# The mixing product of two-adapter groups from stacked high and low parts: two fp32r products per tile in place of one fp32 product

## The chip, the cores and the metric

The kernel runs on one core of a Trainium2 chip. The metric is device time in microseconds (us); lower is better. A profiled execution gives a trace of every instruction of the core's engines: TensorE (PE, with its weight loads PEld), VectorE (DVE), ScalarE (ACT), GpSimd (POOL) and SyncE (SP, which here only issues transfers).

## The reference

Two blocks with residual connections work on 128 sequences of 32 tokens and 512 features. The first block picks one of eight 512x512 matrices per sequence and adds a low-rank Fourier update. The second block is the one the change touches:

```python
def _L1_cond_ref(x, W_gate, ..., lora_indices, layer_idx):       # gated FFN, width F = 1376
    def lora_add(base, inp, A, B):                               # rank 16, one of 16 adapters per sequence
        ...
        return base + jnp.einsum('bor,bnr->bno', Bb, t) * SCALE
    ...
def _L1_ffn_ref(x, W, b, A, Bm, Wr):
    base_out = jnp.einsum('bsi,oi->bso', x, W) + b
    gates = jax.nn.softmax(jnp.einsum('bsi,ei->bse', x, Wr), axis=-1)        # 4 experts
    proj_r = jnp.einsum('bsi,eri->bser', x, A)                               # rank 8
    lora_out = jnp.einsum('bser,eor->bseo', proj_r, Bm)
    return base_out + jnp.einsum('bse,bseo->bso', gates * SCALE, lora_out)
...
x = x + _L1_ffn_ref(_L1_cond_ref(x, ...), ...)
```

## The kernel before

After a preparation (the second layer's weights are folded into the down projection, sequences are sorted by adapter, the first block is applied) the kernel works through 16 groups of 8 sequences, 256 tokens each, as two tiles (u = 0, 1) of 128 tokens. Within a group the width F is cut into 11 blocks (f = 0 to 10). A number x is kept as a high part rounded to fp32r and a low part x - high, and a large product is made of three fp32r products (high with high, high with low, low with high).

**TensorE's order** is written out by hand and unrolled over all groups. In step f it does `base` (L734: 24 products of 256 columns, gate and up projections of block f), `lora_b` (L772: adapter products, ending the block), at some steps one part of `post` for the group before, and `down` (L792) of block f - 2. Steps 0 and 1 of the next group are woven into the end of a group. `PE_POST` puts the parts at steps 2, 3, 5 and 6. `by_kind` (L727) branches in a register at run time: a group whose two halves use one adapter each (a pair) takes shorter tables.

**`post(h, at)`**, once per group h while group h + 1 runs, makes the last mix. `keep_sums` (L1492) on VectorE at f = 0 writes the masked rank-16 sums of `down` to `comb` (two instructions of 64 columns) and adds the down projection to `xo`. Then TensorE transposes `comb` (part 0, f = 2), ScalarE copies it to `td_t`, TensorE multiplies it with the router columns of `b2` (part 1, f = 3), VectorE and ScalarE make the softmax (parts 2 to 4), TensorE transposes `comb` again (part 4, f = 5), ScalarE copies it to `comb_t`, and part 5 at f = 6 is the **mixing product**: `comb_t` (97 rows: 64 of the two times four adapters, 32 of the experts, one of ones for the bias) times `b2` (97 x 512), in fp32, one per tile. Part 6 at f = 7 adds it to `xo`, which SyncE stores.

**VectorE in one step** runs the part of `post` that `DVE_POST` names, then `split_b` (L1439), which makes `b_x` of block f + 1 for `lora_b`, then waits for ScalarE's Silu of block f (L1100), multiplies (L1530), makes the low parts of the down adapters (`w2_lo`) and of the activations (`act_lo`). At f = 0 `keep_sums` follows `act_lo`, so `b_x` of block 2 comes behind it. ScalarE's step is alike: `b_hi`, Silu, `w2_hi`, `act_hi`, and its part of `post`. Both run groups 1 to 14 in a loop of two groups.

**SyncE** issues all loads; `load_b2` (L428) brings the rows of `b2` for the 8 sequences, `b2_loaded` counts them.

Of the kernel before, what the change touches and what calls it, by code (L numbers as in the profile page):

```python
# [32 lines left out]
P = 128  # L33
# [3 lines left out]
E1, R1 = 4, 8  # L37
# [19 lines left out]
CW = DR + E1 * R1 + 1  # L57
# [7 lines left out]
PE_POST, ACT_POST, DVE_POST = {2: 0, 3: 1, 5: 4, 6: 5}, {2: 0, 4: 3, 5: 4}, {4: 2, 5: 4, 7: 6}  # L65
# [13 lines left out]
K_END = K_HI + 1  # L79


def constants():
# [19 lines left out]
    c[:, K_HI] = i // TAIL != 1  # L102
    return c
# [29 lines left out]
def adaln_ffn_program(nc, d, out):  # L133
    ctx = ExitStack()
    with ctx:
# [3 lines left out]
        def dram(name, shape):  # L139
# [32 lines left out]
        b_sign = Z.place("b_sign", [P, NG], F32)  # L172
        x0 = Z.at
# [76 lines left out]
        td_t = Y.place("td_t", [DR, GT], F32)  # L250
# [23 lines left out]
        ad = X.place("ad", [P, GB, FB, R], F32)  # L274
        agu_hi = X.place("agu_hi", [P, KC * 2, GB, R], F32R)
        agu_lo = X.place("agu_lo", [P, KC * 2, GB, R], F32R)

# [47 lines left out]
            sem(n) for n in ("comb_transposed", "comb_t_ready", "mix_done", "out_ready"))  # L325
        out_stored = [sem(f"out_stored{k}") for k in range(2)]
# [50 lines left out]
        def _(sp):  # L377
# [50 lines left out]
            def load_b2(g, loras):  # L428
                wait(sp, mix_done, 2 * g)
                for j in range(GB):  # L430
                    rows = (j % SPT) * R
                    sp.dma_start(b2[rows:rows + R, j // SPT, :], b2_dram[bass.ds(loras[j] * R, R), :]).then_inc(b2_loaded, 16)
# [141 lines left out]
            for u in range(2):  # L574
                sp.dma_start(b2[DR:CW, u, LP:W2C], d["bm"]).then_inc(b2_loaded, 16)
# [20 lines left out]
        def _(pe):  # L596
# [226 lines left out]
            def post(h, at):  # L823
# [59 lines left out]
        def _(act):  # L883
# [206 lines left out]
            def body(g, par, turn, first, last):  # L1090
                for f in range(FB):
# [27 lines left out]
            for at in range(5):  # L1119
# [12 lines left out]
        def _(dve):  # L1132
# [49 lines left out]
            def order_keys():  # L1182
# [18 lines left out]
                for k, a in enumerate((c[:, :, 0:1], c[:, :, GB - 1:GB])):  # L1201
# [12 lines left out]
                                  ALU.mult, ALU.add).then_inc(order_ready, 1)  # L1214
                dve.tensor_scalar(b_sign[:, :], spair[:, :], cst[:, K_HI:K_HI + 1], -1.0, ALU.mult, ALU.add).then_inc(order_ready, 1)
# [243 lines left out]
            def post(h, at, par):  # L1459
                if at == 2:  # L1460
# [10 lines left out]
                elif at == 4:  # L1471
# [20 lines left out]
            def keep_sums(g, par):  # L1492
# [136 lines left out]
```

## Time and profile before

| what | us |
|---|---|
| median of 3 runs (lowest, highest) | 1155.98 (1155.87, 1156.59) |
| the profiled execution's own time | 1156.09 |
| its span, first to last instruction | 1154.2 |
| busy in the span: PE | 1108.9 (96%) |
| DVE | 519.8 (45%) |
| ACT | 437.0 (38%) |

The profiled execution's time is 1.9 us above its span (what lies around the first and last instruction) and 0.1 us above the median. A busy time counts an instruction from its start to its modelled end; matmuls overlap, so the distance from start to start tells what one costs in a row of them.

### The profile page before, as it was taken

Reading aid. Unit: us, or ns where it says so; the run is one execution under the profiler, and the core shown is the slowest. Engines: PE = TensorE matmul, PEld = TensorE weight load, DVE = VectorE, ACT = ScalarE, POOL = GpSimd, SP = SyncE. Lnnn points to the kernel's source line nnn. Section 1 sums busy time; section 2 is a strip of 40 time slices with the busy share of each in tenths; the row PEclk is TensorE's granted clock in tenths of the full one; section 3 lists DMA queues with packets and bytes.
Section 4 is the critical chain, followed back from the end, with each engine's and each line's share of the span. In section 5 each row is a group of like instructions: output and inputs, shape, how many; then the busy total and the mean of one; then the engine's idle time right before and its main releaser. Section 6 shows DMA issues by size and latency. Waiting matters only on the chain.

```text
span 1154.2 us, 26378 instructions
## 1 busy us (share of the span) xinstructions
PE 1108.9 (96%) x7996; PEld 1048.6 (91%) x7997; DVE 519.8 (45%) x1505; ACT 437.0 (38%) x1230; POOL 4.6 (0%) x12
## 2 busy tenths in 40 slices
PE   6999899678999999999999999999999999999997
PEld 6788668478999999999999999999999999999996
DVE  5465554534535343434353444343435353444442
ACT  4333322334434334334343434242434343334432
POOL 0000000000000000000000000000000000000000
PEclk9999999888999999999999999999999999999998
DMA  7431786343332222223232323222222223232311
GB/s 287 169 134 51 227 258 195 124 111 104 77 86 75 69 74 74 72 69 79 67 87 61 84 56 87 62 80 64 78 71 71 71 72 78 71 74 71 79 27 28
DMA packets 118601, 108.94 MB, mean 94 GB/s; under 512 B 53648, under 2 KB 89744, under 8 KB 117562
## 3 DMA queue, kind: packets, MB, share of 16 engines
q1 hardware_dynamic: 110378, 88.61, 27.8%
q10 hardware_dynamic: 6928, 12.76, 2.9%
q0 software_dynamic: 1152, 5.64, 1.7%
q8 instruction: 94, 1.54, 0.6%
q14 instruction: 49, 0.40, 0.1%
HBM read 86.04 MB, written 20.88 MB: 93 GB/s over the span
## 4 chain that ended last, share of the span: by engine, by line
PE 88%; SPq 4%; DMA 4%; issue 2%; DVE 1%; ACT 1%; DVEq 0%; ACTq 0%
PE bank L752 43%; PE bank L815 25%; PE bank L599 4%; PE bank L786 4%; PE bank L601 4%; PE bank L600 4%; DMA x_sorted<-x1o 3%; PE bank L845 3%; DMA bdn<-in_b_down 1%; PE bank L722 1%; SPq L399 1%; PE bank L834 1%; SPq L389 1%; SPq L407 1%; SPq L426 1%
## 5 line engine op out<-in xcount | busy, mean ns | idle before, releaser
L1530 DVE TENSOR_TENSOR sg<-sg,bank 128x256 f32<-128x256 f32 (+1 forms) x176 | 73.7, 419 | 322.4 <-ACT sg L1100 322.4
L752 PE MATMUL bank<-xt_hi,wg_hi 128*128 128x256 f32 x704 | 199.9, 284 | 2.8 <-DVE wu_lo L1142 1.9
L1100 ACT ACTIVATE sg<-bank 128x256 f32<-128x256 f32 (+1 forms) x176 | 67.5, 384 | 352.4 <-PE bank L786 352.4
L752 PE MATMUL bank<-xt_hi,wu_lo 128*128 128x256 f32 x704 | 199.8, 284 | 0.0
L752 PE MATMUL bank<-xt_hi,wu_hi 128*128 128x256 f32 x704 | 199.8, 284 | 0.0
L752 PE MATMUL bank<-xt_lo,wu_hi 128*128 128x256 f32 x704 | 199.7, 284 | 0.0
L752 PE MATMUL bank<-xt_lo,wg_hi 128*128 128x256 f32 x704 | 199.7, 284 | 0.0
L752 PE MATMUL bank<-xt_hi,wg_lo 128*128 128x256 f32 x704 | 199.6, 284 | 0.0
L815 PE MATMUL bank<-w_hi,act_hi 128*128 128x274 f32 (+1 forms) x704 | 165.7, 317 | 0.2 <-ACT act_hi L885 0.2
L815 PE MATMUL bank<-w_hi,act_lo 128*128 128x274 f32 (+1 forms) x704 | 152.2, 297 | 0.0
L815 PE MATMUL bank<-w_lo,act_hi 128*128 128x274 f32 (+1 forms) x704 | 152.0, 298 | 0.0
L752 PEld LDWEIGHTS bank<-xt_hi,wg_hi 128*128 128x128 f32 x704 | 135.1, 192 | 3.4 <-issue 2.3
L752 PEld LDWEIGHTS bank<-xt_hi,wu_lo 128*128 128x128 f32 x704 | 135.5, 192 | 0.0
L752 PEld LDWEIGHTS bank<-xt_hi,wu_hi 128*128 128x128 f32 x704 | 135.5, 192 | 0.0
L752 PEld LDWEIGHTS bank<-xt_lo,wu_hi 128*128 128x128 f32 x704 | 135.5, 192 | 0.0
L752 PEld LDWEIGHTS bank<-xt_hi,wg_lo 128*128 128x128 f32 x704 | 134.9, 192 | 0.0
L752 PEld LDWEIGHTS bank<-xt_lo,wg_hi 128*128 128x128 f32 x704 | 134.8, 192 | 0.0
L815 PEld LDWEIGHTS bank<-w_hi,act_hi 128*128 128x128 f32 (+1 forms) x704 | 113.4, 190 | 11.1 <-issue 9.5
L815 PEld LDWEIGHTS bank<-w_lo,act_hi 128*128 128x128 f32 (+1 forms) x704 | 114.7, 190 | 0.0
L815 PEld LDWEIGHTS bank<-w_hi,act_lo 128*128 128x128 f32 (+1 forms) x704 | 114.6, 190 | 0.0
L885 ACT ACTIVATE act_hi<-sg 128x256 fp32r<-128x256 f32 (+1 forms) x176 | 73.5, 418 | 66.9 <-DVE sg L1530 66.9
L1443 DVE SCALAR_TENSOR_TENSOR b_x<-b_hi,b_sign,bst 128x256 fp32r<-128x256 f32 (+1 forms) x176 | 83.7, 476 | 22.9 <-ACT b_hi L885 21.2
(204 smaller groups left out, 1540.5 us busy)
## 6 DMA issues: line engine op xcount, KB each, us to landing
bst<-in_b_gu SPq DMA_DIRECT2D x128, 92.0 KB, 2.9
bst<-in_b_gu SPq DMA_DIRECT2D x128, 80.0 KB, 2.7
xs<-in_x SPq DMA_DIRECT2D x136, 64.0 KB, 2.3
x_sorted<-x1o ACTq DMA_DIRECT2D x34, 256.0 KB, 2.4
agu<-in_a_gu SPq DMA_DIRECT2D x128, 64.0 KB, 1.8
xo<-x_sorted SPq DMA_DIRECT2D x128, 64.0 KB, 1.8
out<-xo SPq DMA_DIRECT2D x124, 64.0 KB, 1.6
ad<-in_a_down SPq DMA_DIRECT2D x128, 48.0 KB, 1.8
```

The lines of the kernel that those rows point to most:

```text
L389: sp.dma_start(agu[:, j, :], d["a_gu"][loras[j]]).then_inc(agu_loaded, 16)
L599: pe.matmul(dst, lhs[0], rhs[0], start=start, stop=False)
L600: pe.matmul(dst, lhs[0], rhs[1], start=False, stop=False)
L601: return pe.matmul(dst, lhs[1], rhs[0], start=False, stop=stop)
L752: return pe.matmul(dst[:, q * GT:(q + 1) * GT], w[k][:, c, cols], (xt_hi, xt_lo)[m][:, c, :], start=(at == 0), stop=False, skip_group_chec ...
L786: last = pe.matmul(dst[0:FW[f], q * GT:(q + 1) * GT], b[0:rows, q, 0:FW[f]], t[0:rows, q, :], start=False, stop=(q == 1 and n == len(terms ...
L815: last = pe.matmul(bank[2 * u + h][:, a:b], lhs, table[0:w, f, c0 + a:c0 + b], start=(f == 0 and table is w2_hi and lhs is a_hi), stop=(f ...
L845: pe.matmul(m_bank[u][:, :], comb_t[:, u * P:(u + 1) * P], b2[:, u, LP:W2C], start=True, stop=True)\
L885: return act.activation(dst, src, ACT.Copy)
L1100: act.activation(sg[k][0:FW[f], :], gu_bank[k][0:FW[f], 0:GT], ACT.Silu).then_inc(silu_done, 1)
L1443: dve.scalar_tensor_tensor(b_x[k][:, :, 0:FW[f]], b_hi[k][:, :, 0:FW[f]].bitcast(F32), b_sign[:, bass.ds(g, 1)], bst[h][:, :, c0:c0 + FW[f ...
L1530: dve.tensor_tensor(s, s, gu_bank[k][0:FW[f], GT:2 * GT], ALU.mult).then_inc(mul_done, 1)
```

## The change

The 97 rows of the mix are cut in two halves of 32 adapter rows. The columns of `comb` move: rows 0 to 31 are the adapters that a pair's tile uses first, 32 to 63 the experts, 64 the ones, 65 zeros, and 66 to 97 the other 32 adapter rows, which a pair leaves zero (`comb_at`, `C_G`, `C_ONE`, `C_I`, `CW` = 98). For a pair the mixing product of a tile is two fp32r products into the same bank: `mc[0]` (128 rows: the 64 rows of the high part of comb, twice) with `mw[0]` (128 rows: the high part of `b2`, below it the low part), then `mc[1]` (66 rows: the low part, and two rows of ones) with `mw[1]` (66 rows: the high part of `b2`, the bias in its rows 64 and 65). Groups that are no pair keep the fp32 product. The first table's space is that of `agu_hi` and `agu_lo`, which only such groups use.

```diff
-PE_POST, ACT_POST, DVE_POST = {2: 0, 3: 1, 5: 4, 6: 5}, {2: 0, 4: 3, 5: 4}, {4: 2, 5: 4, 7: 6}
+PE_POST, ACT_POST, DVE_POST = {2: 0, 3: 1, 5: 4, 6: 5}, {2: 0, 3: 1, 4: 3, 5: 4}, {4: (2, 1), 5: (4,), 6: (5,), 7: (6,)}
...
+        mw = [over_agu.place(f"mw{k}", [P, D], F32R) for k in range(2)]
+        mc = [over_agu.place("mc0", [P, GT], F32R), X.place("mc1", [C_ONE + 2, GT], F32R)]
...
+        def comb_at(j):
+
+            return (0 if j // SPT != j % SPT // 2 else C_I) + j % 2 * R
...
-                sp.dma_start(b2[DR:CW, u, LP:W2C], d["bm"]).then_inc(b2_loaded, 16)
+                sp.dma_start(b2[C_G:C_ONE + 1, u, LP:W2C], d["bm"]).then_inc(b2_loaded, 16)
+                sp.dma_start(b2[C_ONE + 1:C_ONE + 2, u, LP:W2C], d["bm"][ER:ER + 1, :]).then_inc(b2_loaded, 16)
...
                     pe.wait_ge(comb_t_ready, h + 1)
-                    for u in range(2):
-                        pe.matmul(m_bank[u][:, :], comb_t[:, u * P:(u + 1) * P], b2[:, u, LP:W2C], start=True, stop=True)\
-                            .then_inc(mix_done, 1)
+                    pe.wait_ge(mc_lo_ready, h + 1)
+                    pe.wait_ge(mw_ready, h + 1)
+
+                    def mix(pair):
+                        for u in range(2):
+                            cols = slice(u * P, (u + 1) * P)
+                            if pair:
+                                pe.matmul(m_bank[u][:, :], mc[0][:, cols], mw[0][:, :], start=True, stop=False)
+                                last = pe.matmul(m_bank[u][:, :], mc[1][:, cols], mw[1][0:C_ONE + 2, :], start=False, stop=True)
+                            else:
+                                last = pe.matmul(m_bank[u][:, :], comb_t[:, cols], b2[:, u, LP:W2C], start=True, stop=True)
+                            last.then_inc(mix_done, 1)
+
+                    by_kind(h, mix)
...
+                elif at == 1:
+                    act.wait_ge(b2_loaded, 16 * GB * (h + 1) + 64)
+                    wait(act, mix_done, 2 * h)
+                    if not isinstance(h, int) or h < NG - 1:
+                        act.wait_ge(lora_a_done, h + 2)
+                    copy(mw[0][0:C_ONE + 2, :], b2[0:C_ONE + 2, 0, LP:W2C]).then_inc(mw_hi_ready, 1)
...
                 elif at == 4:
+                    act.reg_load(act_pair, is_pair[0:1, bass.ds(h, 1)])
+                    with act.If_eq(act_pair, 0):
+                        act.wait_ge(comb_transposed, h + 1)
+                        copy(comb_t[:, :], m_bank[1][0:CW, 0:GT])
                     act.wait_ge(comb_transposed, h + 1)
-                    copy(comb_t[:, :], m_bank[1][0:CW, 0:GT]).then_inc(comb_t_ready, 1)
+                    copy(mc[0][0:C_ONE, :], m_bank[1][0:C_ONE, 0:GT])
+                    copy(mc[0][C_ONE:P, :], m_bank[1][0:C_ONE, 0:GT]).then_inc(comb_t_ready, 1)
...
+                if at == 1:
+                    dve.wait_ge(mw_hi_ready, h + 1)
+                    dve.scalar_tensor_tensor(mw[1][0:C_ONE + 2, :], mw[0][0:C_ONE + 2, :].bitcast(F32), bias_sign[0:C_ONE + 2, 0:1],
+                                             b2[0:C_ONE + 2, 0, LP:W2C], ALU.mult, ALU.add).then_inc(mw_bias_ready, 1)
+                    dve.wait_ge(mw_bias_ready, h + 1)
+                    lo(mw[0][C_ONE:P, :], b2[0:C_ONE, 0, LP:W2C], mw[0][0:C_ONE, :]).then_inc(mw_ready, 1)
+                elif at == 5:
+                    dve.wait_ge(comb_t_ready, h + 1)
+                    lo(mc[1][0:C_ONE, :], m_bank[1][0:C_ONE, 0:GT], mc[0][0:C_ONE, :]).then_inc(mc_lo_ready, 1)
...
-                    dve.scalar_tensor_tensor(comb[:, u, 0:DR], mask_down[:, u, :], 0.5, b[:, c0:c0 + DR], ALU.mult, ALU.mult)\
-                        .then_inc(td_ready, 1)
+                    for n in range(2):
+                        r, at = n * DR // 2, comb_at(u * SPT + 2 * n)
+                        last = dve.scalar_tensor_tensor(comb[:, u, at:at + DR // 2], mask_down[:, u, r:r + DR // 2], 0.5,
+                                                        b[:, c0 + r:c0 + r + DR // 2], ALU.mult, ALU.mult)
+                    last.then_inc(td_ready, 1)
...
-                            dve.memset(comb[:, :, :], 1.0).then_inc(ones_set, 1)
+                            dve.wait_ge(stage_lo, ST_N)
+                            dve.memset(comb[:, :, 0:C_ONE + 1], 1.0)
...
+                            dve.memset(mc[1][C_ONE:C_ONE + 2, :].bitcast(F32), 1.0).then_inc(ones_set, 1)
...
+                    if f == 9 and last:
+                        post(g, 1, par)
```

For the last group, part 1 runs at f = 9 of that group on ScalarE and VectorE, ahead of the end.

TensorE's order at f = 6, before: the end of `lora_b`, the mix (L845) and the start of `down` (L815).

```order
L731 UNCONDITIONAL_BRANCH
L845 MATMUL bank<-b_127,comb_t 128x512 [waits comb_t_ready]
L845 MATMUL bank<-b_127,comb_t 128x512
L729 COMPARE_AND_BRANCH [waits act_hi_ready,act_lo_ready,ad_lo_ready,ad_hi_ready]
L815 MATMUL bank<-w_hi,act_hi_135 128x274
```

The same place of the change (`lora_b` is L801 there, `down` L830, the branch of `by_kind` L744 and L746).

```order
L746 UNCONDITIONAL_BRANCH
L744 COMPARE_AND_BRANCH [waits mw_ready,mc_lo_ready,comb_t_ready]
L866 MATMUL bank<-mw_162,mc_164 128x512
L867 MATMUL bank<-mw_163,mc_165 128x512
L866 MATMUL bank<-mw_162,mc_164 128x512
L867 MATMUL bank<-mw_163,mc_165 128x512
L744 UNCONDITIONAL_BRANCH
L869 MATMUL bank<-b_128,comb_t 128x512 x2
L746 UNCONDITIONAL_BRANCH
L744 COMPARE_AND_BRANCH [waits act_hi_ready,act_lo_ready,ad_lo_ready,ad_hi_ready]
L830 MATMUL bank<-w_hi,act_hi_136 128x274
```

The place of the products stays; the waits move from the product to a branch of their own, and three semaphores are waited for.

VectorE's order at f = 0 and 1 in the loop, before: from the first masked sum of `keep_sums` to `b_x` of block 2.

```order
L1509 SCALAR_TENSOR_TENSOR comb<-mask_down,bank 128x64 [waits comb_transposed,down_done]
L1507 REGISTER_ALU
L1509 SCALAR_TENSOR_TENSOR comb<-mask_down,bank 128x64 [waits lp_copied]
L1515 TENSOR_TENSOR xo_145<-xo_145,bank 128x206 [waits lp_copied]
L1516 TENSOR_TENSOR xo_145<-xo_145,bank 128x306
L1514 REGISTER_ALU
L1515 TENSOR_TENSOR xo_145<-xo_145,bank 128x270 [waits lp_copied]
L1516 TENSOR_TENSOR xo_145<-xo_145,bank 128x242
L1442 REGISTER_ALU
L1443 SCALAR_TENSOR_TENSOR b_x_151<-b_hi_149,b_sign,bst_156 128x256 [waits b_hi_ready]
```

The same stretch of the change.

```order
L1564 SCALAR_TENSOR_TENSOR comb<-mask_down,bank 128x32 [waits comb_transposed,down_done]
L1564 SCALAR_TENSOR_TENSOR comb<-mask_down,bank 128x32
L1560 REGISTER_ALU
L1564 SCALAR_TENSOR_TENSOR comb<-mask_down,bank 128x32 [waits lp_copied]
L1564 SCALAR_TENSOR_TENSOR comb<-mask_down,bank 128x32
L1571 TENSOR_TENSOR xo_146<-xo_146,bank 128x206 [waits lp_copied]
L1572 TENSOR_TENSOR xo_146<-xo_146,bank 128x306
L1570 REGISTER_ALU
L1571 TENSOR_TENSOR xo_146<-xo_146,bank 128x270 [waits lp_copied]
L1572 TENSOR_TENSOR xo_146<-xo_146,bank 128x242
L1486 REGISTER_ALU
L1487 SCALAR_TENSOR_TENSOR b_x_152<-b_hi_150,b_sign,bst_157 128x256 [waits b_hi_ready]
```

Two sums of 64 columns have become four of 32; all that follows, `b_x` of block 2 included, keeps its order behind them.

ScalarE's order at f = 5 in the loop, before: from the second `w2_hi` to `b_hi` of block 7.

```order
L885 ACTIVATE w_hi<-ad 128x64 [waits down_done]
L885 ACTIVATE w_hi<-ad 128x64
L885 ACTIVATE act_hi_136<-sg_141 128x256 [waits down_done,mul_done]
L885 ACTIVATE comb_t<-bank 97x256 [waits comb_transposed]
L885 ACTIVATE b_hi_148<-bst_157 128x256 [waits gu_done]
```

The same stretch of the change (`copy` is L911 there).

```order
L911 ACTIVATE w_hi<-ad 128x64
L911 ACTIVATE act_hi_137<-sg_142 128x256 [waits down_done,mul_done]
L1115 ISA
L1115 TENSOR_LOAD is_pair
L1116 COMPARE_AND_BRANCH
L911 ACTIVATE comb_t<-bank 98x256 [waits comb_transposed]
L1116 UNCONDITIONAL_BRANCH
L911 ACTIVATE mc_164<-bank 64x256 [waits comb_transposed]
L911 ACTIVATE mc_164<-bank 64x256
L911 ACTIVATE b_hi_149<-bst_158 128x256 [waits gu_done]
```

For a pair the one copy has become a register load, a branch and two copies; VectorE's low part of `mc` then stands at the head of f = 6.

## Rows read from the trace of the kernel before

**Rows 1.** The page's busy times (share of the span) and instructions of each engine.

```profile
PE 1108.9 (96%) x7996; PEld 1048.6 (91%) x7997; DVE 519.8 (45%) x1505; ACT 437.0 (38%) x1230; POOL 4.6 (0%) x12
```

**Rows 2.** Stretches: us, busy and count of each engine, PE clock, DMA share, GB/s.

```profile
320.00:1138.00 818.00, 817.96 (x6390) 798.58 (x6389) 353.68 (x1145) 323.29 (x1003) 0.00 (x0) 1.00 0.27 71
1138.00:1154.20 16.20, 8.43 (x39) 5.28 (x37) 5.08 (x18) 2.58 (x7) 0.00 (x0) 0.78 0.12 32
...
608.54:614.98 6.44, 6.44 (x44) 5.48 (x44) 3.15 (x8) 1.46 (x6) 0.00 (x0) 1.00 0.00 0
614.98:619.70 4.72, 4.72 (x41) 4.72 (x40) 0.99 (x5) 1.38 (x5) 0.00 (x0) 1.00 0.35 86
588.39:593.36 4.97, 4.97 (x43) 4.97 (x42) 4.51 (x16) 3.18 (x14) 0.00 (x0) 1.00 0.37 99
644.20:649.57 5.37, 5.36 (x42) 5.09 (x42) 4.71 (x17) 3.14 (x13) 0.00 (x0) 1.00 0.35 95
```

**Rows 3.** Groups of instructions by line: busy us, mean ns, idle before and releaser.

```profile
L786 PE MATMUL bank<-t_x,b_x 96*128 96x256 f32 (+1 forms) x352 | 71.7, 285 | 6.9 <-DVE b_x L1443 6.9
...
L845 PE MATMUL bank<-b,comb_t 97*128 97x512 f32 x64 | 31.6, 617 | 0.5 <-ACT comb_t L885 0.5
```

**Rows 4.** TensorE in order of time, 512-column fp32r products: first and last of 57.

```profile
69.71 0.39 PE L601 MATMUL bank<-weff_hi,wa_lo 128*128 128x512 f32 x1
...
82.40 0.39 PE L600 MATMUL bank<-weff_lo,wa_hi 128*128 128x512 f32 x1
```

**Rows 5.** VectorE and TensorE in order of time, f = 1 and 2 of group 6.

```profile
588.42 0.35 DVE L1509 SCALAR_TENSOR_TENSOR comb<-mask_down,bank 128x64 f32<-128x64 f32 x2
588.69 0.36 DVE L1515 TENSOR_TENSOR xo<-xo,bank 128x206 f32<-128x206 f32 x1
...
590.02 0.48 DVE L1443 SCALAR_TENSOR_TENSOR b_x<-b_hi,b_sign,bst 128x256 fp32r<-128x256 f32 x1
...
591.11 0.40 PE L786 MATMUL bank<-t_x,b_x 96*128 96x256 f32 x2
...
591.50 0.52 PE L815 MATMUL bank<-w_hi,act_hi 96*128 96x274 f32 x2
```

**Rows 6.** The same in group 7.

```profile
644.60 0.35 DVE L1509 SCALAR_TENSOR_TENSOR comb<-mask_down,bank 128x64 f32<-128x64 f32 x2 [0.21 <-DVE mask_down L1496]
...
646.19 0.48 DVE L1443 SCALAR_TENSOR_TENSOR b_x<-b_hi,b_sign,bst 128x256 fp32r<-128x256 f32 x1
...
646.95 0.49 PE L786 MATMUL bank<-t_x,b_x 96*128 96x256 f32 x2
...
647.67 0.54 PE L815 MATMUL bank<-w_hi,act_hi 96*128 96x274 f32 x2
```

**Rows 7.** VectorE in order of time, f = 4 and 5 of group 6.

```profile
602.43 0.42 DVE L1530 TENSOR_TENSOR sg<-sg,bank 128x256 f32<-128x256 f32 x1 [3.22 <-ACT sg L1100]
...
605.47 0.29 DVE L1481 SCALAR_TENSOR_TENSOR comb<-lp,sm 128x32 f32<-128x32 f32 x2
605.67 0.48 DVE L1443 SCALAR_TENSOR_TENSOR b_x<-b_hi,b_sign,bst 128x256 fp32r<-128x256 f32 x1
```

**Rows 8.** ScalarE's copy, VectorE's step and TensorE's mix, f = 5 and 6 of group 6.

```profile
607.93 0.37 ACT L885 ACTIVATE comb_t<-bank 97x256 f32<-97x256 f32 x1
...
608.06 0.43 DVE L1142 TENSOR_TENSOR act_lo<-sg,act_hi 128x256 fp32r<-128x256 f32 x1 [0.21 <-ACT act_hi L885]
...
611.48 1.88 PE L845 MATMUL bank<-b,comb_t 97*128 97x512 f32 x4
```

**Rows 9.** ScalarE's first copy behind a register load and a branch, all groups.

```profile
L885 ACT ACTIVATE wg_hi<-agu 128x128 fp32r<-128x128 f32 x16 | 4.9, 309 | 3.8 <-issue 3.8
```

**Rows 10.** The end, in order of time: all engines.

```profile
1146.04 0.39 ACT L885 ACTIVATE comb_t<-bank 97x256 f32<-97x256 f32 x1 [1.48 <-PE bank L840]
...
1146.47 3.34 PE L845 MATMUL bank<-b,comb_t 97*128 97x512 f32 x4 [0.47 <-ACT comb_t L885]
...
1149.85 0.69 DVE L1490 TENSOR_TENSOR xo<-xo,bank 128x512 f32<-128x512 f32 x1 [1.02 <-PE bank L845]
```

More of the change, by code:

```diff
@@ L56 @@
 W2T = DR + W2C + DR
-CW = DR + E1 * R1 + 1
+ER = E1 * R1
+C_G, C_ONE, C_I = DR // 2, DR // 2 + ER, DR // 2 + ER + 2
+CW = C_I + DR // 2
 HALF = (DR + W2C) // 2
@@ L78 @@
 K_HI = K_DPAIR + GB
-K_END = K_HI + 1
+K_BIAS = K_HI + 1
+K_END = K_BIAS + 1
 def constants():
@@ L102, in constants @@
     c[:, K_HI] = i // TAIL != 1
+    c[:, K_BIAS] = -1.0 * (i == C_ONE + 1)
     return c
@@ L172, in adaln_ffn_program @@
         b_sign = Z.place("b_sign", [P, NG], F32)
+        bias_sign = Z.place("bias_sign", [P, 1], F32)
         x0 = Z.at
@@ L325, in adaln_ffn_program @@
             sem(n) for n in ("comb_transposed", "comb_t_ready", "mix_done", "out_ready"))
+        mw_hi_ready, mw_bias_ready, mw_ready, mc_lo_ready = (
+            sem(n) for n in ("mw_hi_ready", "mw_bias_ready", "mw_ready", "mc_lo_ready"))
         out_stored = [sem(f"out_stored{k}") for k in range(2)]
@@ L430, in load_b2 @@
                 for j in range(GB):
-                    rows = (j % SPT) * R
+                    rows = comb_at(j)
                     sp.dma_start(b2[rows:rows + R, j // SPT, :], b2_dram[bass.ds(loras[j] * R, R), :]).then_inc(b2_loaded, 16)
@@ L1030, in split_agu @@
                     wait(act, lora_a_done, g)
+                    if not isinstance(g, int) or g > 1:
+                        act.wait_ge(mix_done, 2 * g - 2)
                     copy(agu_hi[:, :, :, :], agu[:, :, :].rearrange("p b (q r) -> p q b r", r=R))
@@ L1075, in post @@
                     act.wait_ge(td_transposed, h + 1)
-                    copy(td_t[:, :], m_bank[1][0:DR, 0:GT]).then_inc(td_t_ready, 1)
+                    copy(td_t[:, :], m_bank[1][0:CW, 0:GT]).then_inc(td_t_ready, 1)
+                elif at == 1:
[4 more added lines that the diff above has]
+                    copy(mw[0][0:C_ONE + 2, :], b2[0:C_ONE + 2, 0, LP:W2C]).then_inc(mw_hi_ready, 1)
                 elif at == 3:
@@ L1112, in body @@
                         split_agu(g + 1)
+                    if f == 9 and last:
+                        post(g, 1)
                 if not last:
@@ L1118, in _ @@
             keep_lp(NG - 1)
-            for at in range(5):
+            for at in (0, 3, 4):
                 post(NG - 1, at)
@@ L1409, in split_agu @@
                     dve.wait_ge(tail_hi_ready, g + 1)
+                    if not isinstance(g, int) or g > 1:
+                        dve.wait_ge(mix_done, 2 * g - 2)
                     lo(agu_lo[:, :, :, :], agu[:, :, :].rearrange("p b (q r) -> p q b r", r=R), agu_hi[:, :, :, :])
@@ L1481, in post @@
                         dve.scalar_tensor_tensor(
-                            comb[:, u, DR:DR + E1 * R1].rearrange("p (e r) -> p e r", e=E1),
+                            comb[:, u, C_G:C_ONE].rearrange("p (e r) -> p e r", e=E1),
                             lp[:, u, E1:LP].rearrange("p (e r) -> p e r", e=E1), 2.0,
@@ L1522, in body @@
                     if not first and f in DVE_POST:
-                        post(g - 1, DVE_POST[f], 1 - par)
+                        for at in DVE_POST[f]:
+                            post(g - 1, at, 1 - par)
                     if f + 1 < FB:
@@ L1536, in body @@
                         if f == FB - 1:
-                            dve.memset(comb[:, :, :], 1.0).then_inc(ones_set, 1)
+                            dve.wait_ge(stage_lo, ST_N)
+                            dve.memset(comb[:, :, 0:C_ONE + 1], 1.0)
+                            dve.memset(comb[:, :, C_ONE + 1:C_ONE + 2], 0.0)
+                            dve.memset(comb[:, :, C_I:CW], 1.0)
+                            dve.memset(b2[C_G:C_ONE, :, 0:LP], 0.0)
+                            dve.memset(b2[C_ONE:C_ONE + 2, :, 0:LP], 0.0)
+                            dve.memset(mc[1][C_ONE:C_ONE + 2, :].bitcast(F32), 1.0).then_inc(ones_set, 1)
                             dve.wait_ge(ones_set, 1)
@@ L1542, in body @@
                         split_agu(g + 1)
+                    if f == 9 and last:
+                        post(g, 1, par)
                 if not last:
@@ L1548, in _ @@
             keep_sums(NG - 1, 1)
-            for at in range(7):
+            for at in (2, 4, 5, 6):
                 post(NG - 1, at, 1)
```

10 lines of the change are left out of this document (6 added, 4 removed).

## The prediction

> **What bounds the kernel now.** The busy times of the page come first: TensorE is busy for 96% of the span, VectorE for 45%, ScalarE for 38% [rows 1]. A share over the whole span hides the stages, so the table of stretches comes next: from 320 to 1138 us, the groups of the second block, TensorE works 817.96 of 818.00 us at a granted clock of 1.00, while VectorE has 354 us and ScalarE 323 us of work there [rows 2]. What TensorE is spared in that stretch shortens the run by as much, unless another engine then comes late. "Busy" covers each product to its modelled end, though, so short holes don't show; the lengths of single steps show them. A plain step f takes 4.72 us, the step with the mix 6.44 us [rows 2]: the four fp32 passes of the mix (x64 in 16 groups, so two passes per tile [rows 3]) cost 1.72 us, 0.43 us each. Step f = 2 has two transposes more than a plain step and takes 4.97 us in group 6, but 5.37 us in group 7 [rows 2]: there 0.40 us are lost.
>
> That loss matters here. In group 7, `b_x` of block 2 is finished at 646.19 + 0.48 = 646.67 us, `lora_b` starts at 646.95 us with 0.28 us in between, and the first product of `down` starts at 647.67 us, 1.00 us after `b_x` [rows 6]. In group 6 `b_x` is finished at 590.50 us and `down` starts at 591.50 us, again 1.00 us later, yet `lora_b` started at 591.11 us without being held [rows 5]. I read a fixed lead: TensorE's issue needs about 1.0 us from that wait through the branch, the transposes and the next branch, while its work there lasts less than 0.4 us. So in group 6 `b_x` is just in time and in group 7 it is 0.40 us late. Of the 15 groups in which this step has a `post`, seven are like group 7 (5.27 to 5.46 us) and eight like group 6 (4.97 to 5.15 us). Whatever `keep_sums` gains in length ahead of `b_x` is thus TensorE's loss.
>
> **The change part by part.**
>
> *The products.* All 16 groups are pairs: `lora_b` has 352 products, that is one per half in 176 blocks, where a group that is no pair would have three [rows 3]. So all take the new branch. Per group, four fp32 passes (1.72 us) go and four fp32r products of 512 columns come. Such products, each with its own weights, stand 0.2266 us apart elsewhere: 57 of them from 69.71 to 82.40 us, 12.69 / 56 [rows 4]. Four cost 0.91 us, so a group saves 0.81 us. Bounds from the nearest rows: half an fp32 pass (0.215 us, saving 0.86), and the modelled length of such a product with no overlap at all (0.39 us [rows 4], saving 0.16), against which the 57 in a row speak, each with its own weight load. I take the row of the same shape. Fifteen groups in the steady stretch: 12.2 us (at best 12.9, at the far end 2.4).
>
> The Trainium skill (TensorE: Matmul & The Clock Gate, Back-to-back issue gap) gives a gap of N/2.4 + 2.5 ns for an isolated product, about 0.216 us at 512 columns. By it a group would save 0.86 us and the sum would come out 0.7 us lower. The trace has 0.2266 us with a weight load for each product, and the sum goes by that.
>
> *`keep_sums`.* Two sums of 64 columns take 0.27 us to the next instruction (588.42 to 588.69 us [rows 5]). Two of 32 columns from `lp` take 0.20 us (605.47 to 605.67 us [rows 7]). Four of 32 then take 0.40 us: 0.13 us more, in front of `b_x` of block 2. By the fixed lead above this goes to TensorE in nearly every group: 15 x 0.13 = 2.0 us. The bounds: nothing, if the lead is not fixed; and 4 x 0.19 us (a single one's length, 0.29 less 0.10 [rows 7]), so 0.49 us more, 7.4 us in all. A gain is excluded, since work is added. I take 2.0, the pair of the same shape.
>
> *The operands of `mc`, f = 5 and 6.* ScalarE's one copy at 607.93 us (0.37 us [rows 8]) becomes a register load, a branch (3.8 us over 14, 0.27 us each, [rows 9]) and two copies: done by about 608.9 us. VectorE's `act_lo` ends at 608.5 us [rows 8], so it waits 0.4 us for them and adds a low part (0.43 us, as `act_lo`): 609.4 us. The mix starts at 611.48 us [rows 8]. Of the 2.1 us in between, the lead of 1.0 us is wanted; 1.1 us are spare. Queued behind VectorE's wait are `b_x` of block 7 and the product with Silu of block 6, both wanted only after the mix. Cost: nothing; if the spare were used up, every further us would be TensorE's.
>
> *The operands of `mw`, f = 3 and 4.* ScalarE gets a 512-column copy, VectorE two 512-column instructions of about 0.69 us ([rows 10] has that for its 512 columns). VectorE is idle for 3.22 us at f = 4 before Silu of block 4 [rows 7], which covers 1.4 us. `b_x` of block 5 moves by the same 1.4 us and is wanted a whole step later. Cost: nothing.
>
> *Once.* Five short clears more at the end of group 0, one copy at the start, two one-row transfers on SyncE ahead of `load_b2`: nothing, as no wait on them is near the path. Part 1 of the last group runs at f = 9 on engines that are idle for most of a step.
>
> *The end.* Here every link counts. Before: copy at 1146.04, mix at 1146.47, last `xo` at 1149.85 us [rows 10]. After: 0.13 us from `keep_sums`, 0.39 us for a second copy, 0.47 us for the low part: the mix starts near 1147.46 us. The granted clock averages 0.78 in this stretch [rows 2], and the four passes last 3.34 us instead of some 1.9 [rows 8, 10], so much of the mix ran at the lower of the two levels (1.2 and 2.4 GHz). At the lower level four products take about 4 x 0.43 = 1.7 us and 0.2 us to the end, so the last `xo` starts at 1149.35 us: 0.5 us gained (0 to 1.3, the latter at the full clock).
>
> **The sum.** 1156.09 us (the profiled execution's own time) - 12.2 + 2.0 - 0.5 = 1145.4 us. That execution lies 0.1 us above the median, so the median comes to **1145.3 us**, 0.9% less.
>
> **The rivals.**
>
> *Nothing is given back at f = 2.* Then 1155.98 - 12.2 - 0.5 = 1143.3 us. For it speaks that group 6 loses nothing today; against it that its 1.00 us is exactly that of group 7, which does lose.
>
> *A branch on the way of the mix.* The waits move from a product to a branch with a jump behind it. If TensorE's issue cannot get ahead of three branches in one step, each group pays up to the 0.27 us that a load and branch cost ScalarE [rows 9]: 15 x 0.27 = 4.1, so 1149.4 us. Against it: a plain step already has two branches, with 0.24 us of work in between, and keeps its 4.72 us [rows 2], and the new ones have 0.9 us of products between them.
>
> A page has a stronger form of this rival. The Trainium skill (Runtime: NRT & Kernel Launch, Instruction fetch mechanics) says that a taken branch whose target is not held costs a fetch before the engine goes on. No step of the steady stretch shows such a stall behind the branches that are there.
>
> *Dearer sums.* With the upper bound at f = 2: 1145.3 + 5.4 = 1150.7 us.
>
> *Slower.* VectorE could run the four sums one by one, each with the 0.21 us that the first one waits behind `mask_down` in group 7 [rows 6]: 4 x (0.19 + 0.21) = 1.6 us, 1.33 more than now. Then a group loses 1.33 - 0.81 = 0.52 us: 15 x 0.52 - 0.5 = 7.3, so 1163.3 us. It decides from about 0.28 us per sum. Against it: the pair of [rows 7] has no such wait in between.
>
> *The change does nothing it says*, if groups were no pairs: about 1156 us plus the added sums. [rows 3] excludes it but for a misreading.
>
> **How the numbers follow.** Chances: the forecast 0.77 (its own range 1144.0 to 1147.5 us), nothing given back 0.09, branch 0.06, dearer sums 0.04, slower 0.03, nothing 0.01. The range of 8 in 10 reaches to the rival below and the branch rival above, with the better bound of the products around the former: 1142.8 to 1149.6 us. Products with no overlap (1155.1 us) are left out as under 2 in 100. About 0.2% (2.3 us) is what a measurement of this kernel can tell from no change. Faster by more: 0.95, within: 0.02, slower: 0.03.
>
> **What the changed profile would show.** The step with the mix at 5.6 us instead of 6.44; step f = 2 longer by some 0.13 us in both kinds of group, with `down` still 1.0 us behind `b_x`; four sums in about 0.40 us; the low part of `mc` ending some 2 us ahead of the mix; no wait of TensorE on `mc` or `mw`; the last `xo` some 0.5 us earlier against the second copy of `comb` than now. The prediction would be wrong if products with 66 and 128 rows stood further apart than 0.23 us, if f = 2 did not lengthen or lengthened by several tenths, or if a hole opened in front of `down` at f = 6.

## The result, and the profile after

| | before | after |
|---|---|---|
| median of four runs, us (lowest, highest) | 1155.92 (1155.60, 1156.59) | 1141.53 (1140.27, 1146.17) |
| ratio after / before, 95% interval | | 0.9886 (0.9865 to 0.9906) |
| the profiled execution's time, its span | 1156.09, 1154.2 | 1140.27, 1138.4 |

The kernel became 1.1% faster, 14.4 us. The forecast was 1145.3 us with a range from 1142.8 to 1149.6: the time lies 3.8 us under the one and 1.3 us under the other.

The page's row of busy times, as in [rows 1]:

```profile
PE 1093.4 (96%) x7996; PEld 1046.5 (92%) x7997; DVE 552.3 (49%) x1591; ACT 454.0 (40%) x1262; POOL 4.6 (0%) x12
```

TensorE issues as many products as before and is busy for 15.5 us less; VectorE has 32 us and ScalarE 17 us more to do, and neither shows in the time. The stretches answer to [rows 2]: step f = 2 of groups 6 and 7, then f = 3 and f = 6 of group 6, the long stretch and the end (us, busy of PE, PEld, DVE, ACT, POOL, then PE clock, DMA share, GB/s).

```profile
582.26:587.38 5.12, 5.12 (x42) 4.96 (x41) 4.66 (x19) 3.10 (x14) 0.00 (x0) 1.00 0.39 101
637.10:642.59 5.49, 5.46 (x43) 5.02 (x41) 4.86 (x20) 3.11 (x14) 0.00 (x0) 1.00 0.34 92
587.38:592.56 5.18, 5.18 (x44) 5.18 (x43) 1.90 (x7) 1.96 (x7) 0.00 (x0) 1.00 0.30 80
602.25:607.90 5.65, 5.65 (x45) 5.48 (x44) 2.71 (x9) 2.35 (x8) 0.00 (x0) 1.00 0.06 19
320.00:1123.00 803.00, 802.72 (x6388) 795.63 (x6387) 383.46 (x1220) 339.51 (x1033) 0.00 (x0) 1.00 0.28 72
1123.00:1138.40 15.40, 6.51 (x35) 4.76 (x33) 5.07 (x20) 2.92 (x7) 0.00 (x0) 0.78 0.13 34
```

The mix step took 6.44 us in [rows 2] and takes 5.65 us. Step f = 2 was 4.97 and 5.37 us and is 5.12 and 5.49 us. The third row is the surprise. Step f = 3 of the kernel before, which the prediction never looked at, reads:

```profile
593.20:598.70 5.50, 5.50 (x44) 5.32 (x43) 2.15 (x9) 1.69 (x6) 0.00 (x0) 1.00 0.34 92
```

It lost 0.32 us. TensorE's only work beyond a plain step there is part 1 of `post`, the fp32 product of `td_t` with the router columns of `b2`, one per tile (L834 before, L849 after). Below it is called the router product.

A step is the distance from the first product of one `base` to that of the next. Its means over the 15 groups that carry a `post`, from TensorE's order of time in the two traces, give this account:

| step | before | after | x 15 | forecast |
|---|---|---|---|---|
| f = 6 (the mix) | 6.441 | 5.650 | -11.9 | -12.2 |
| f = 1 and 2 together | 10.223 | 10.364 | +2.1 | +2.0 |
| f = 3 (router product) | 5.506 | 5.174 | -5.0 | none |
| all others, largest difference 0.008 | | | +0.1 | 0 |
| the `base` of f = 9 of the last group to the end of the span | 25.48 | 25.26 | -0.2 | -0.5 |
| sum | | | -14.9 | -10.7 |

Read directly, from the first `base` product of group 1 to the last instruction, it is 1154.2 - 298.59 = 855.6 us before and 1138.4 - 297.59 = 840.8 us after: 14.8 us less. The other 1.0 us between the two profiled executions lies ahead of group 1, where the change adds only a few short instructions that run once.

**Step f = 3 in detail.** TensorE's products and its weight loads (PEld) in order of time, group 6 of the kernel before:

```profile
596.08 0.40 PE L786 MATMUL bank<-t_x,b_x 96*128 96x256 f32 x2
596.41 0.63 PE L834 MATMUL bank<-b,td_t 64*128 64x36 f32 x4
596.97 0.54 PE L815 MATMUL bank<-w_hi,act_hi 128*128 128x274 f32 x2
...
596.40 0.52 PEld L834 LDWEIGHTS bank<-b,td_t 64*128 64x128 f32 x4
596.97 0.30 PEld L815 LDWEIGHTS bank<-w_hi,act_hi 128*128 128x128 f32 x2
```

The same place of the kernel after:

```profile
590.26 0.40 PE L801 MATMUL bank<-t_x,b_x 96*128 96x256 f32 x2
590.50 0.53 PE L849 MATMUL bank<-b,td_t 98*128 98x36 f32 x4
590.87 0.52 PE L830 MATMUL bank<-w_hi,act_hi 128*128 128x274 f32 x2
...
590.38 0.53 PEld L849 LDWEIGHTS bank<-b,td_t 98*128 98x128 f32 x4
590.84 0.30 PEld L830 LDWEIGHTS bank<-w_hi,act_hi 128*128 128x128 f32 x2
```

The shapes differ: 64x36 before, 98x36 after, since `td_t` has grown with `comb`. With 98 rows the load begins 0.12 us ahead of the product and beside `lora_b`. With 64 rows it begins 0.01 us ahead, and the load of `down` behind it begins together with its product (596.97 us). From `lora_b` to `down` it was 0.89 us and is 0.61 us. More rows are cheaper here, which asks for a test.

**The mix.** VectorE's low part and TensorE's products in order of time, group 6, at the place of [rows 8]:

```profile
602.83 0.42 DVE L1183 TENSOR_TENSOR mc<-bank,mc 64x256 fp32r<-64x256 f32 x1 [0.48 <-ACT mc L911]
...
605.36 0.40 PE L866 MATMUL bank<-mw,mc 128*128 128x512 f32 x1
605.59 0.40 PE L867 MATMUL bank<-mw,mc 66*128 66x512 f32 x1
605.82 0.40 PE L866 MATMUL bank<-mw,mc 128*128 128x512 f32 x1
606.06 0.39 PE L867 MATMUL bank<-mw,mc 66*128 66x512 f32 x1
606.28 0.29 PE L830 MATMUL bank<-w_hi,act_hi 128*128 128x274 f32 x1
```

Four products from 605.36 to 606.28 us are 0.92 us, 0.23 each. The low part of `mc` is ready at 603.25 us, 2.1 us ahead of them.

### The profile page after: what moved, and what is told of

Read it like the earlier page. It is cut to its first block, busy times and chain, and to the rows that moved or that the text cites. A ratio compares the mean times of both kernels' runs of the same rounds, so it can differ in the third digit from the quotient of the medians.

```text
span 1138.4 us, 26636 instructions
## 1 busy us (share of the span) xinstructions
PE 1093.4 (96%) x7996; PEld 1046.5 (92%) x7997; DVE 552.3 (49%) x1591; ACT 454.0 (40%) x1262; POOL 4.6 (0%) x12
## 4 chain that ended last, share of the span: by engine, by line
PE 89%; SPq 4%; DMA 3%; issue 2%; DVE 1%; ACT 0%; ACTq 0%; DVEq 0%
PE bank L767 43%; PE bank L830 25%; PE bank L614 4%; PE bank L616 4%; PE bank L615 4%; PE bank L801 4%; DMA x_sorted<-x1o 1%; DMA bdn<-in_b_down 1%; PE bank L737 1%; SPq L413 1%; PE bank L866 1%; PE bank L867 1%; SPq L403 1%; SPq L421 1%; SPq L440 1%
## 5 line engine op out<-in xcount | busy, mean ns | idle before, releaser
L830 PE MATMUL bank<-w_hi,act_hi 128*128 128x274 f32 (+1 forms) x704 | 158.9, 307 | 0.4 <-ACT act_hi L911 0.2
L830 PE MATMUL bank<-w_hi,act_lo 128*128 128x274 f32 (+1 forms) x704 | 152.2, 298 | 0.0
L830 PE MATMUL bank<-w_lo,act_hi 128*128 128x274 f32 (+1 forms) x704 | 151.8, 297 | 0.0
L830 PEld LDWEIGHTS bank<-w_hi,act_hi 128*128 128x128 f32 (+1 forms) x704 | 113.6, 191 | 6.0 <-issue 4.2
L830 PEld LDWEIGHTS bank<-w_lo,act_hi 128*128 128x128 f32 (+1 forms) x704 | 114.7, 190 | 0.0
L830 PEld LDWEIGHTS bank<-w_hi,act_lo 128*128 128x128 f32 (+1 forms) x704 | 114.5, 190 | 0.0
L911 ACT ACTIVATE act_hi<-sg 128x256 fp32r<-128x256 f32 (+1 forms) x176 | 73.6, 418 | 70.2 <-DVE sg L1587 70.2
```

Source lines behind the costliest of these rows:

```text
L830: last = pe.matmul(bank[2 * u + h][:, a:b], lhs, table[0:w, f, c0 + a:c0 + b], start=(f == 0 and table is w2_hi and lhs is a_hi), stop=(f ...
L911: return act.activation(dst, src, ACT.Copy)
```

## The experiments

In each trace the second block is read on its own, from group 1's first `base` product to the last instruction, because the preparation moves by several us from execution to execution: that product starts between 296.4 and 304.6 us in the traces of this study. The kernels for which no time of the whole run is given below ran once, so of them only the steps and the second block are read.

| run | second block, us | its step that was asked about |
|---|---|---|
| before | 855.6 | f = 3: 5.51; f = 6: 6.44 |
| after, and once more | 840.8, 840.9 | f = 3: 5.17, 5.18; f = 2: 5.35, 5.35; f = 6: 5.65, 5.65 |
| before, router product on 97 rows | 850.7 | f = 3: 5.18 |
| before, on 65 rows | 851.5 | f = 3: 5.18 |
| after, on 64 rows | 846.0 | f = 3: 5.50 |
| after, on 32 rows | 845.6 | f = 3: 5.49 |
| after, one tile on 64 rows | 844.5 | f = 3: 5.41 |
| after, mix without branch | 841.4 | f = 6: 5.65 |
| after, second mixing product on 64 rows | 853.4 | f = 6: 6.42 |
| the same, grouped by height | 847.6 | f = 6: 6.04 |
| after, two sums of 64 columns | 838.9 | f = 2: 5.21 |
| after, `b_x` ahead of the additions | 834.9 | f = 2: 4.96 |

**The changed kernel once more**, on the chip of the 97-row run, the 64-row run and the better version.

> The changed kernel itself, timed beside the three others of this group. Its four runs so far lie between 1140.3 and 1146.2 us; the profiled one is the shortest. If the 3.9 us below the forecast belong to the groups of the second block (theory: step f = 3 is 0.33 us shorter), the median stays near 1141.5 us and the step with the router product takes 5.18 us again. Rival: the forecast's 1145.3 us were right and the profiled run was lucky in the preparation; then the median moves to 1144 us or above.

Measured: 1144.44 us (1143.04 to 1147.30, four runs), before 1155.62 (13 runs), ratio 0.9893 (0.9864 to 0.9921). The steps repeat to 0.01 us and the second block to 0.1 us, but group 1 began at 304.56 us in this profiled execution and at 297.59 us in the earlier one. So each theory has its part: the second block is 14.7 us shorter than before again, f = 3 included, and the earlier profiled execution had the shorter preparation. The two ratios lie within each other's intervals. By this median the time falls inside the forecast's range, but that is no support for the forecast: in the second block, which repeats, it was 4.1 us off (10.7 against 14.8), and what lies ahead of that block was longer here.

Whether the changed kernel also pays something ahead of group 1 is open. Each run's span less the second block of its trace, an estimate, leaves 302.1 us on average for these four runs and 298.4 us for the 13 of the kernel before on the same chip. The 64-row run and `b_x` first, variants of the changed kernel, have 300.9 and 300.2 us; the 97-row run, a variant of the kernel before, has 298.7. The first four runs of the changed kernel give 299.7 us. In the traces group 0 takes 65.3 us before and 65.3 and 65.5 after, so a difference would lie ahead of it; these single traces can't tell a cost from scatter.

**The router product alone, on the kernel before.**

```diff
-td_t = Y.place("td_t", [DR, GT], F32)
+td_t = Y.place("td_t", [97, GT], F32)
...
-pe.matmul(..., td_t[:, u * P:(u + 1) * P], b2[0:DR, u, 0:LP], ...)
+pe.matmul(..., td_t[:, u * P:(u + 1) * P], b2[0:97, u, 0:LP], ...)
...
-copy(td_t[:, :], m_bank[1][0:DR, 0:GT])
+copy(td_t[:, :], m_bank[1][0:97, 0:GT])
...
+dve.wait_ge(stage_lo, ST_N)              # once, at the end of group 0
+dve.memset(b2[DR:97, :, 0:LP], 0.0)
```

> The kernel before, with one thing of the change: the router product of post part 1 takes 97 rows instead of 64 (the added rows of the table are zero, so the result is the same). Theory: the product with 64 rows holds TensorE up when it enters and leaves it, 0.33 us per group; with 97 rows step f = 3 falls from 5.51 to about 5.18 us, 15 x 0.33 = 5 us, so about 1151 us. Rival: the gain of step f = 3 comes from another edit of the change (the order of ScalarE or VectorE around it); then nothing moves and the time is 1156 us.

Measured: 1151.08 us (nine runs), ratio 0.9959 (0.9941 to 0.9977), second block 4.9 us shorter. Step f = 3 of group 6:

```profile
591.60:596.78 5.18, 5.18 (x44) 5.18 (x43) 1.89 (x7) 1.69 (x6) 0.00 (x0) 1.00 0.28 76
```

The part of the change that the prediction left out, made alone, brings a third of the gain. The rival (another edit around it) falls.

**The reverse, on the kernel after.**

```diff
-td_t[:, u * P:(u + 1) * P], b2[:, u, 0:LP]
+td_t[0:64, u * P:(u + 1) * P], b2[0:64, u, 0:LP]
```

> The changed kernel with the router product on 64 rows again; it leaves out the terms of each tile's second adapters, so it is for its time alone. Theory: step f = 3 goes from 5.18 back to 5.5 us and the run from 1141.5 to about 1146.5 us, within 1.2 us of the forecast. Rival (another edit made step f = 3 shorter): 1141.5 us and 5.18 us.

Measured: 1149.53 us (five runs, 1146.03 to 1149.90), 5.1 us above the changed kernel of the same chip, ratio 0.9939 (0.9918 to 0.9961); second block 5.1 us longer. The 1146.5 us were expected against the first four runs; the distance, 5 us, came out. The step:

```profile
589.65:595.14 5.49, 5.49 (x45) 5.31 (x43) 2.13 (x9) 2.20 (x7) 0.00 (x0) 1.00 0.33 93
```

**Where the bound lies: 65 rows on the kernel before, 32 on the one after.** The edits are those above with 65 for 97, and with 32 for 64.

> The kernel before with the router product on 65 rows (one row of zeros more than its 64). With 97 rows step f = 3 fell from 5.51 to 5.18 us. If what matters is only that there are more than 64 rows, one row more is enough: 5.18 us again, and from the start of group 1's steps to the last instruction 850.7 us instead of 855.6. If the cost falls with the number of rows, step f = 3 stays at about 5.5 us.

> The changed kernel with both router products on 32 rows (it leaves out the second adapters and is for its time alone). With 64 rows step f = 3 took 5.50 us, with 65, 97 and 98 rows 5.18. If 32 rows are of the same kind as 64, 5.50 us; if a smaller product of another kind costs more or less, the step shows it.

Measured: step f = 3 takes 5.18 us with 65 rows and 5.49 us with 32 (group 6 of each):

```profile
594.44:599.62 5.18, 5.18 (x45) 5.18 (x44) 1.89 (x7) 1.68 (x6) 0.00 (x0) 1.00 0.30 81
```

```profile
590.52:596.01 5.49, 5.49 (x45) 5.31 (x44) 2.11 (x9) 2.19 (x7) 0.00 (x0) 1.00 0.31 77
```

It isn't a matter of size but of kind: 65, 97 and 98 rows are of one kind, 32 and 64 of another. The 65-row kernel's second block came out at 851.5 us, 0.8 us above the expectation; its steps up to the `base` of f = 9 of the last group agree with those of 97 rows within 0.1 us (825.3 and 825.2 us), so this lies behind it, at the end.

**Would the mix have suffered likewise?**

```diff
-mc[1][:, cols], mw[1][0:C_ONE + 2, :]
+mc[1][0:64, cols], mw[1][0:64, :]
```

> The changed kernel with the second mixing product on 64 rows in place of 66; it leaves out the bias, so it is for its time alone. The two router products on 64 rows, one after the other, cost 0.33 us per group more than on 98: one entry and one exit. Here products of 64 and of 128 rows alternate, so there are two entries and two exits. If each entry and exit costs, step f = 6 grows by about 0.66 us, from 5.65 to 6.3 us, which is most of what the change gained there. If it belongs to the fp32 product alone (its loads of weights come in several passes) and not to one of fp32r, step f = 6 stays at 5.65 us.

Measured: step f = 6 grew to 6.42 us, by 0.77 us. The weight loads (the idle time ahead of each in brackets) and the step, group 6:

```profile
607.90 0.19 PEld L866 LDWEIGHTS bank<-mw,mc 128*128 128x128 f32 x1
608.33 0.18 PEld L867 LDWEIGHTS bank<-mw,mc 64*128 64x128 f32 x1 [0.24 <-issue]
608.76 0.19 PEld L866 LDWEIGHTS bank<-mw,mc 128*128 128x128 f32 x1 [0.25 <-issue]
609.19 0.18 PEld L867 LDWEIGHTS bank<-mw,mc 64*128 64x128 f32 x1 [0.24 <-issue]
609.61 0.30 PEld L830 LDWEIGHTS bank<-w_hi,act_hi 128*128 128x128 f32 x2 [0.24 <-issue]
```

```profile
604.90:611.32 6.42, 6.42 (x44) 5.45 (x43) 3.49 (x10) 2.36 (x8) 0.00 (x0) 1.00 0.06 17
```

Only the first load, between two products of more than 64 rows, runs ahead. The four others come at a change from one kind to the other, and TensorE's weight path idles for 0.24 to 0.25 us ahead of each. The fp32r product pays as well as the fp32 one. With two rows fewer, the change's 0.79 us at f = 6 would have been 0.02 us (6.441 to 6.416).

**Is it the change of kind or the product?** The same two heights, in another order: 128, 128, 64, 64.

```diff
+for u in range(2):
+    ...
+    pe.matmul(m_bank[u][:, :], mc[0][:, u * P:(u + 1) * P], mw[0][:, :], start=True, stop=False)
 for u in range(2):
     ...
-    pe.matmul(m_bank[u][:, :], mc[0][:, cols], mw[0][:, :], start=True, stop=False)
-    last = pe.matmul(m_bank[u][:, :], mc[1][:, cols], mw[1][0:C_ONE + 2, :], start=False, stop=True)
+    last = pe.matmul(m_bank[u][:, :], mc[1][0:64, cols], mw[1][0:64, :], start=False, stop=True)
```

> As the run with the second mixing product on 64 rows (the bias left out, for its time alone), but in the order: both products of 128 rows, then both of 64. There the two kinds alternated and step f = 6 grew by 0.77 us, to 6.42 us. If what costs is each change between the kinds, two changes are left of four and step f = 6 takes about 6.03 us. If each product of 64 rows costs by itself, it stays at 6.42 us.

```profile
603.94:609.99 6.05, 6.05 (x45) 5.32 (x44) 3.12 (x9) 2.36 (x8) 0.00 (x0) 1.00 0.07 18
```

Half the changes, half the loss: 0.39 us (mean 6.04 us), so 0.19 to 0.20 us per change in either order. This takes for granted that the order alone costs nothing; no run has it with 66 rows. A second test of it, on the router product:

```diff
-td_t[:, u * P:(u + 1) * P], b2[:, u, 0:LP]
+td_t[0:CW if u == 0 else 64, u * P:(u + 1) * P], b2[0:CW if u == 0 else 64, u, 0:LP]
```

> The changed kernel with the router product of the second tile alone on 64 rows, that of the first on 98 (the second adapters' terms are left out in one tile, for its time alone). If each change between the kinds costs, there is one entry and one exit as with both on 64: step f = 3 takes 5.50 us. If each product costs by itself, half: 5.34 us.

Measured: a mean of 5.41 us, between the two expectations (5.50 and 5.34). One entry and one exit cost 0.23 us here and 0.32 us with both products on 64 rows. The entry now stands between two short products of 36 columns and not behind `lora_b`; that a change costs less where less could run beside it fits this, but no run shows it apart, and it stays open.

**The branch.** The mixing products without `by_kind` (`mix(True)` in place of `by_kind(h, mix)`).

> The changed kernel without the branch around the mixing products (all 16 groups are pairs, so the result is the same). The forecast had the branch at nothing, with a rival of up to 0.27 us per group. Nothing: step f = 6 stays at 5.65 us. The rival: 5.65 falls, at most to 5.38 us.

Step f = 6 is 5.65 us, as with it. The branch costs nothing, as the forecast had it; its rival falls.

**The sums.**

```diff
-for n in range(2):
-    ...
-    last = dve.scalar_tensor_tensor(comb[:, u, at:at + DR // 2], ...)
+last = dve.scalar_tensor_tensor(comb[:, u, 0:DR], mask_down[:, u, :], 0.5, b[:, c0:c0 + DR], ...)
```

> The changed kernel with the masked sums written in two instructions of 64 columns, as before; they land in the wrong columns of comb, so it is for its time alone. By the forecast the four sums of 32 columns cost TensorE about 0.13 us in step f = 2 through b_x; measured were 0.18 us between the two kernels. So step f = 2 should fall from 5.35 us (mean of the 15 groups) to between 5.17 and 5.22 us, and the second block by 2 to 2.7 us. Rival: the longer step comes from something else that the change moved there; then 5.35 us stay.

Step f = 2 fell from 5.35 to 5.21 us, as expected, and the second block by 1.9 us, just less than the 2 to 2.7 expected (the forecast's term is 2.0). The other 0.04 us of the step belong to its border: f = 1 is 0.04 us shorter in the kernel after than before and stays so here.

**A better version: `b_x` first.** On VectorE at f = 0, `split_b` of block 2 moves from behind `keep_sums` into it, between the sums and the additions to `xo`.

```diff
-            def keep_sums(g, par):
+            def keep_sums(g, par, then=None):
...
                     last.then_inc(td_ready, 1)
+                if then is not None:
+                    then()
                 for u in range(2):
...
-                    if f + 1 < FB:
+                    if f + 1 < FB and (first or f != 1):
                         split_b(g, par, f + 1)
...
-                        keep_sums(g - 1, 1 - par)
+                        keep_sums(g - 1, 1 - par, lambda: split_b(g, par, 2))
```

> The changed kernel with VectorE's b_x of block 2 moved ahead of the four additions to xo, right behind the masked sums. The forecast's reading of step f = 2 was that down starts a fixed 1.0 us behind the end of b_x. If so, b_x ends some 1.3 us earlier, the hold goes, and step f = 2 takes 4.96 us (a plain step of 4.72 and two transposes of 0.12) instead of 5.21 and 5.50: 8 x 0.25 + 7 x 0.54 = 5.8 us, so about 1136 us. Rival: what holds down is the additions to xo (it also waits for them at f = 2), which end 0.4 us later here; then the step grows by up to 0.4 us, to 1147 us. No change would mean that neither holds it.

Measured: 1136.52 us (four runs, 1135.28 to 1139.33), 7.9 us under the changed kernel of the same chip; ratio to before 0.9825 (0.9797 to 0.9852). It beats both. The second block is 6.0 us shorter, against 5.8 us worked out; the other 1.9 us of the 7.9 lie ahead of group 1, where this edit does nothing. Group 7, VectorE and TensorE in order of time, in the kernel after:

```profile
637.67 0.49 DVE L1564 SCALAR_TENSOR_TENSOR comb<-mask_down,bank 128x32 f32<-128x32 f32 x4 [0.21 <-DVE mask_down L1549]
638.08 0.36 DVE L1571 TENSOR_TENSOR xo<-xo,bank 128x206 f32<-128x206 f32 x1
...
639.40 0.48 DVE L1487 SCALAR_TENSOR_TENSOR b_x<-b_hi,b_sign,bst 128x256 fp32r<-128x256 f32 x1
...
640.16 0.49 PE L801 MATMUL bank<-t_x,b_x 96*128 96x256 f32 x2
...
640.88 0.53 PE L830 MATMUL bank<-w_hi,act_hi 96*128 96x274 f32 x2
```

and in the better version, its step f = 2 last:

```profile
640.19 0.49 DVE L1564 SCALAR_TENSOR_TENSOR comb<-mask_down,bank 128x32 f32<-128x32 f32 x4 [0.21 <-DVE mask_down L1549]
640.61 0.48 DVE L1487 SCALAR_TENSOR_TENSOR b_x<-b_hi,b_sign,bst 128x256 fp32r<-128x256 f32 x1
...
642.50 0.40 PE L801 MATMUL bank<-t_x,b_x 96*128 96x256 f32 x2
...
642.88 0.52 PE L830 MATMUL bank<-w_hi,act_hi 96*128 96x274 f32 x2
```

```profile
639.62:644.57 4.95, 4.95 (x43) 4.95 (x42) 4.53 (x19) 2.56 (x12) 0.00 (x0) 1.00 0.37 100
```

In the kernel after, `b_x` ends at 639.88 us and `down` starts 1.00 us later. In the better version it ends at 641.09 us, `lora_b` starts right behind the `base` of its step, at 642.50 us, and `down` 0.38 us later. The additions to `xo`, the rival, end at 642.42 us and `down` is on time all the same.

## Why the prediction was wrong

**The step that failed** is the first of the part-by-part list, *The products*. It counted one product that the change touches, the mix, and the sum carries no term for the router product of post part 1. But `comb` grows in columns, `td_t` takes all of them, and that product goes from 64 to 98 contraction rows. The sum had this step, f = 3, unchanged; it lost 0.33 us in each of 15 groups, 5.0 us. The two runs that change this product alone, in the one kernel and in the other, show 4.9 and 5.1 us. The prediction's range reached down to its rival without the loss at f = 2 and had no room for a gain in a step that it hadn't priced. The time lies nearest to that rival (1143.3 us), but it is f = 3 that brought it there; the loss at f = 2 came as forecast.

The Trainium skill bears on this (TensorEngine Tiling (Array Packing), Tiling Modes and Key Properties): it lists 128, 64 and 32 rows as modes of the array and says that "Changing tiling mode (not just tile) drains the TensorE". The runs agree on the border (64 rows are of another kind than 65) and put the price at 0.19 to 0.20 us for each change in the mix and at 0.16 on average around the two router products. That this drain is what costs the time fits the rows, but no run shows it by itself. Another rule of the Trainium skill (TensorE: Matmul & The Clock Gate, LDWEIGHTS) has the load of weights cost by its columns and not by its rows. The rows agree: 0.18 us with 64 rows, 0.19 us with 128. The load isn't dearer; it starts later, with its product instead of ahead of it.

**Right: the mix.** 0.81 us per group were forecast and 0.79 measured; the step is 5.65 us where 5.6 stood. The products stand 0.23 us apart, as the 57 of [rows 4], with 66 rows as with 128. That they have more than 64 was not seen as a condition; by the run with 64 it decides over nearly all of the gain.

**Right: the sums.** Four take 0.39 and 0.41 us to the next instruction (582.49 to 582.88 and 637.67 to 638.08 us), where 0.40 was forecast, and TensorE pays 0.14 us per group, where 0.13 was. The fixed lead held: `down` follows the end of `b_x` by 1.00 us in group 7, by 0.99 to 1.02 us in 11 of the 15 groups of the kernel after, and never by less. What the 1.0 us is made of, no run shows. The rivals "nothing given back" (f = 1 and 2 would have stayed 10.22 us), "dearer sums" (0.49 us more) and "slower" (1.33 us more) fall.

**Right: what was priced at nothing in the steps.** The operands of `mc` are ready 2.1 us ahead, about the 2 us of the forecast; the branch takes nothing; no step but those named changes by more than 0.01 us. For the instructions that run once, the runs leave it open, as said above.

**The end: half of it.** ScalarE's copies, VectorE's low part, TensorE's mix and the last addition of the kernel after, against [rows 10]:

```profile
1130.49 0.76 ACT L911 ACTIVATE mc<-bank 64x256 fp32r<-64x256 f32 x2 [1.45 <-PE bank L855]
...
1131.28 0.42 DVE L1183 TENSOR_TENSOR mc<-bank,mc 64x256 fp32r<-64x256 f32 x1 [1.32 <-ACT mc L911]
...
1131.93 0.78 PE L866 MATMUL bank<-mw,mc 128*128 128x512 f32 x1 [1.48 <-ACT mc L911]
...
1133.37 0.63 PE L867 MATMUL bank<-mw,mc 66*128 66x512 f32 x1
...
1134.04 0.69 DVE L1543 TENSOR_TENSOR xo<-xo,bank 128x512 f32<-128x512 f32 x1 [0.17 <-PE bank L867]
```

From the copy to the last addition it is 3.55 us, and was 3.81: 0.26 us gained. The forecast's terms give 0.62 us for this part, and 0.5 once the 0.13 us that `keep_sums` adds ahead of the copy are taken off. The mix starts 1.44 us behind the copy, where the forecast's terms give 1.29, and the last addition 2.11 us behind the mix, where they give 1.9. The granted clock is 0.78 in this stretch as before. Even the gain of 0.2 us is uncertain: in the three traces with the mix of the kernel before, the end, counted as in the table of steps, took 25.5, 25.4 and 26.2 us.

**What the sum looks like with the step put right:** 1156.09 - 11.9 + 2.1 - 5.0 + 0.1 - 0.2 = 1141.2 us, and 1.0 us of preparation to the 1140.27 us of the profiled execution.

## What to carry to other kernels

When a tile gets taller or shorter, list every product that reads it, not only the one that is rewritten, and look at the shapes in the trace: two products of 64 contraction rows among taller ones cost 0.32 us for entry and exit here, and rows of zeros that lift them over 64 took that back. Compare two kernels step by step, over the stretch that repeats: step means agreed to 0.01 us where whole runs scattered by 4 to 6 us. Where an engine that is half idle still delays the busiest one, look at its order first: one instruction moved ahead of four brought 6 us.

## What the runs showed of the hardware

- Between products of more than 64 contraction rows and products of 64 or 32, each change costs TensorE time: 0.19 to 0.20 us per change in the mix (0.77 us for four, 0.39 us for two), 0.32 us for an entry and an exit around the two fp32 router products, 0.23 us with one of them. At such a change the load of weights starts 0.00 to 0.01 us ahead of its product; the load of the router product on 98 rows starts 0.12 us ahead.
- The lead of 1.0 us between the end of `b_x` and the start of `down` behind two transposes and a branch is the shortest in both kernels ([rows 5, 6], and 639.88 to 640.88 us after). With `b_x` first, `down` follows it by 1.70 us or more.
- The same program took 297.6 us and 304.6 us up to group 1 in two executions, and with it the whole run varied (span 1138.4 and 1145.5 us).
